# Constant matmuls of the opening regrouped in a two-layer attention kernel

## The edit

The runs of constant matmuls are 12 ahead of E, 1 ahead of N and 9 behind N before; they are 24, 1 and none after. Nothing else differs; the plan's lines break at other places.

```diff
 PE_PLAN = (
-    "Z12:O E:A0 Z1:O N:A0 Z9:O R1:A1 H:B0 P:T R2:B1 R3:C0 R0:C1 G2:B0 G1:B1 G0:C1 W:T S1.1:A S1.0:B V0:T S0.0:C "
-    "S0.1:A V1:O M1:T G3:B0 G4:B1 X1.1:A M0:T X1.0:C S3.0:B S2.0:A O1.1:O X0.0:C S2.1:B S3.1:A O1.0:O M2:T X0.1:C "
-    "T1:T X2.0:B O0.0:O O0.1:O X2.1:A T0:T O2.0:O M3:C0 K1:B K0:A X3.0:C S5.0:B S4.0:A O2.1:O X3.1:C T2:T O3.0:O "
+    "Z24:O E:A0 Z1:O N:A0 R1:A1 H:B0 P:T R2:B1 R3:C0 R0:C1 G2:B0 G1:B1 G0:C1 W:T S1.1:A S1.0:B V0:T S0.0:C S0.1:A "
+    "V1:O M1:T G3:B0 G4:B1 X1.1:A M0:T X1.0:C S3.0:B S2.0:A O1.1:O X0.0:C S2.1:B S3.1:A O1.0:O M2:T X0.1:C T1:T "
+    "X2.0:B O0.0:O O0.1:O X2.1:A T0:T O2.0:O M3:C0 K1:B K0:A X3.0:C S5.0:B S4.0:A O2.1:O X3.1:C T2:T O3.0:O "
     "O3.1:O M4:T K2:B M5:A0 T3:T X4.0:C X5.0:B S6.0:A K3:C O4.0:O S7.0:B M6:C0 S8.0:A T4:T O5.0:O M7:T X6.0:C "
```

## The computation

```python
# x: (8, 32, 32, 32) float32
h = group_norm(x, gamma, beta)            # 8 groups of 4 channels, eps 1e-3
q, k, v = h @ wq + bq, h @ wk + bk, h @ wv + bv
attn = softmax(q k^T * 32**-0.5)          # over all 1024 positions of the image
x = h + (attn @ v) @ wp + bp
# second layer
q, k, v = x @ Wf + bf, x @ Wg + bg, x @ Wh + bh     # q, k: 4 channels
x = gamma1 * (softmax(q k^T) @ v) + x
```

## Baseline

| What | Value |
|---|---|
| time, median of 3 (lowest, highest) | 62.12 us (61.72, 62.54) |
| profiled execution: its time, its span | 62.01 us, 60.2 us |
| TensorE busy, instructions | 54.1 us (90%), 470 |
| VectorE, ScalarE, GpSimd busy | 37.8, 31.2, 5.5 us |
| chain that ended last | PE 77%, DVE 8%, DMA 6% |
| mean granted TensorE clock of the cores | 0.998 to 1.000 |
| first constant matmul starts, all 8 cores | 1.10 us |

### One profiled run, no edit

One profiled execution on the slowest core, in us unless ns is written; L12 is line 12 of the kernel. 1 busy time (PEld: TensorE's weight loads), 2 busy tenths in 40 slices (PEclk: granted clock), 3 DMA queues, 4 the chain that ended last, 5 costly groups with the idle time before them and its releaser, 6 DMA issues.

```text
span 60.2 us, 1216 instructions; the slowest of 8 cores (55.7 to 60.2 us)
## 1 busy us (share of the span) xinstructions
PE 54.1 (90%) x470; PEld 41.1 (68%) x470; DVE 37.8 (63%) x103; ACT 31.2 (52%) x60; POOL 5.5 (9%) x17
## 2 busy tenths in 40 slices
PE   2986999999998999989999999959999999999820
PEld 2655567897996765869787788837475767777600
DVE  1482005367989898957095897598795992165730
ACT  2521042561329936286468472795339868877000
POOL 3890715000000000000000000000000000000000
PEclk9999999999999999999999999999999999999999
DMA  0541600000000000000000000000000000000000
GB/s 0 142 43 46 95 33 0 0 0 0 0 0 11 0 0 0 0 0 0 5 0 0 11 0 0 5 0 0 0 11 0 0 0 0 0 0 22 22 22 22
DMA packets 1245, 0.74 MB, mean 12 GB/s; under 512 B 662, under 2 KB 1240, under 8 KB 1240
## 3 DMA queue, kind: packets, MB, share of 16 engines
q1 hardware_dynamic: 1240, 0.67, 5.6%
HBM read 0.54 MB, written 0.13 MB: 11 GB/s over the span
## 4 chain that ended last, share of the span: by engine, by line
PE 77%; DVE 8%; DMA 6%; ACT 2%; issue 2%; SPq 1%; DVEq 0%
PE o_ps L351 30%; PE pair_b L351 14%; PE t_ps L351 12%; PE pair_c L351 11%; PE pair_a L351 10%; DMA pack_a<-pack_a_in 6%; DVE neg_max L351 4%; ACT probs L351 2%; DVE g_st L351 1%; DVE qs L351 1%; SPq L361 1%; ACT o_sb L351 0%; DVE out_sb L351 0%; DVE rec L351 0%; DVEq L167 0%
## 5 line engine op out<-in xcount | busy, mean ns | idle before, releaser
L351 ACT ACTIVATE probs<-pair_c 128x1024 f32<-128x1024 f32 x9 | 9.2, 1025 | 3.0 <-PE pair_c L351 2.7
L351 PE MATMUL o_ps<-probs,val 128*64 128x128 f32 x128 | 8.8, 279 | 0.0
L351 PE MATMUL o_ps<-probs,xv 128*64 128x128 f32 x128 | 8.3, 278 | 0.0
L351 PEld LDWEIGHTS o_ps<-probs,xv 128*64 128x64 f32 x128 | 6.8, 136 | 1.6 <-issue 1.4
L351 PEld LDWEIGHTS o_ps<-probs,val 128*64 128x64 f32 x128 | 6.8, 136 | 1.2 <-issue 0.6
L351 DVE TENSOR_REDUCE neg_max<-pair_a 128x1 fp32r<-128x1024 f32 (+1 forms) x6 | 7.3, 1219 | 0.5 <-PE pair_a L351 0.5
L351 ACT COPY o_sb<-o_ps 128x128 f32<-128x128 f32 x11 | 2.9, 267 | 7.9 <-PE o_ps L351 7.9
L351 DVE TENSOR_REDUCE neg_max<-pair_b 128x1 fp32r<-128x1024 f32 (+1 forms) x5 | 6.1, 1223 | 1.1 <-PE pair_b L351 1.1
L351 PE MATMUL o_ps<-const-bfloat16-1.0 128*128 128x256 bf16 x22 | 5.2, 412 | 1.1 <-PEq L950 1.1
L351 PEld LDWEIGHTS o_ps<-const-bfloat16-1.0 128*128 128x128 bf16 x22 | 3.3, 156 | 2.2 <-issue 1.1
L351 ACT ACTIVATE probs<-pair_a 128x1024 f32<-128x1024 f32 x4 | 4.1, 1026 | 0.5 <-PE pair_a L351 0.4
(11 more groups left out here) (128 smaller groups left out, 91.8 us busy)
## 6 DMA issues: line engine op xcount, KB each, us to landing
xq<-xq_in SPq DMA_DIRECT2D x1, 128.0 KB, 2.1
out<-out_sb SPq DMA_DIRECT2D x4, 32.0 KB, 1.5
pack_t<-pack_t_in SPq DMA_DIRECT2D x1, 123.5 KB, 2.9
pack_a<-pack_a_in SPq DMA_DIRECT2D x1, 97.0 KB, 3.4
ident<-ident_in SPq DMA_DIRECT2D x1, 64.0 KB, 1.9
pack_w<-pack_w_in SPq DMA_DIRECT2D x1, 60.5 KB
pack_w<-pack_w_in SPq DMA_DIRECT2D x1, 53.6 KB
```

The source lines that it names most:

```text
L351: made = operation(*operands, **options)
```

## Forecast, written ahead of the run

TensorE was taken as the bound (busy 90% of the span, 77% of the chain). Slowest core 56.5 + 0.5 = 57.0 us, plus 1.8 us gives 58.8 us, with late-rise allowance 59.0 us; range 58.0 to 61.6 us.

## Timing with the edit

New time over old: 0.9532, so faster.

The change makes the kernel faster: 59.23 us median of 4 runs (58.95 to 59.64) against 62.22 us (61.72 to 62.54, also 4 runs), a ratio of 0.9532 with a 95% interval of 0.9444 to 0.9620.

A forecast was written before the change was run, and what follows sets the result against it.

The forecast's parts named there:

- The clock rises on all eight: Opening of the kernel: with the pause for pack_a filled, TensorE's clock was expected to rise on all eight cores.
- The constants last to 6.6 us at the low rate; N starts at 5.7 to 6.6 us: Opening: 24 constants from 1.10 us at 0.23 us each; the averaging matmul starts at 5.7 to 6.6 instead of 4.13 us.
- From N to the end of rstd 1.54 us, and the scaled weights w_st done at 8.9 us at the latest: Behind N: rstd takes 1.54 us, two scalings 0.41 and 0.35 us, ending at 8.1 to 8.9 against 7.2 to 8.1 us.
- The nine constant matmuls behind N: 1.17 us, which give most of the later N back: Behind N: removing the nine matmuls saves 1.17 us and gives back most of the cost of N's later start.
- The slowest core: 56.5 + 0.5 = 57.0 us, the time 58.8 us, with an allowance 59.0 us: Whole kernel: slowest span 57.0 us, 3.2 us below 60.2 us; 1.8 us between span and time, some for a late rise.
- The strongest way to the other side: Around N: the clock fails to rise on one core, keeping about 62.3 us; no separate chance, within 2% got 0.16.

## Review

### Why the prediction was right, and what it had wrong

- **Main cause.** The kernel went from 62.22 to 59.23 us because TensorE's clock now rises early on all eight cores. Before, TensorE paused for 0.58 to 0.80 us on four cores, with the clock still low, ahead of N, the averaging matmul, which needs the DMA load pack_a. Those cores worked at half the rate until 13 to 15.7 us and had spans of 59.6 to 60.2 us, the others 55.7 to 56.5 us. The change runs 24 constant matmuls without a break, and all spans are 56.1 to 57.1 us. Two runs show it. With the same number of constant matmuls but a wait put back among them the kernel took 62.36 us, ratio 1.005; within that run a core that paused behind the rise had 57.4 us of span, and the one that paused ahead of it 60.0 us. With just four constant matmuls added to the kernel before, to fill the pause, and nothing removed, it took 58.69 to 59.00 us in three executions, ratio 0.950, and 62.18 us in a fourth, where two cores had long spans again.
- **"The clock rises on all eight."** It did in the traced execution, and no core of the four runs had a span over 57.4 us. The margin was thin: on three cores all 24 were at the low rate, and the rise came just as they ended at 6.38 us.
- **The constants last to 6.6 us at the low rate; N starts at 5.7 to 6.6 us.** They ended at 6.38 us at the latest, 0.213 us from one to the next: twelve took 2.72 us, and 24 took 5.28 us. (The 0.23 us used was a group's duration divided by nine, which spreads the first one's longer time over the others.) N started at 5.50 to 6.53 us.
- **From N to the end of rstd 1.54 us, and the scaled weights w_st done at 8.9 us at the latest.** rstd (GpSimd) ended 1.26 us behind the start of N on core 0 (6.53 to 7.79 us), since N takes 0.28 us at the high rate, where it took 0.56 us on the slow core from which 1.54 us was read. w_st was done at 8.77 us there.
- **The nine constant matmuls behind N: 1.17 us, which give most of the later N back.** This term was too large. With the 24 kept and the nine put back the kernel took 59.70 us, 0.5 us more than the change (the ranges overlap), and the first scores started 0.73 us later, not 1.17 us: without the nine TensorE waits 0.42 us for ScalarE's copy of x_st, with them 0.18 us. On core 0, N came 2.40 us later than before (6.53 against 4.13 us) and the first scores 1.43 us later (10.78 against 9.35 us), so less than half of the delay came back there.
- **The slowest core: 56.5 + 0.5 = 57.0 us, the time 58.8 us, with an allowance 59.0 us.** It was 57.1 us and 59.23 us. The 0.5 us fitted, but it had not been added up from the terms, and that is in part luck: the forecast had w_st done at 8.9 us against 8.1 us on the latest core without a pause, 0.8 us later, and measured it is 8.77 against 8.14 us, 0.63 us later. The step from the slowest span to the time, put at 1.8 us, was 1.7 to 2.3 us in the four executions.
- **What was left out.** The removal was costed only where the clock is high. On a core at the low rate the nine stand 1.6 us ahead of the first scores (13.15 against 11.53 us). With the removal alone (12 constants ahead of E, one ahead of N and none behind it) the kernel took 59.76 us, ratio 0.9675, though the first score pair was still at the low rate on the slowest core. So there is a second road to much of the same gain, and the two parts of the change are no sum: the addition alone gives a ratio of 0.9646, the removal alone 0.9675, both together 0.9532. They hide each other's worth, as the nine delay the first scores by 1.6 us at the low rate and by 0.7 us at the high one.
- **"The strongest way to the other side": the clock fails on one core, as N and the narrow work come too early.** It did not happen in the four runs of the change. The mechanism exists: with the removal alone, three cores that had no pause did not rise until about 10 us or later, and three that had risen fell back (granted clock 0.50 between 8 and 10 us on core 0).

### What to carry to other kernels

A metric that goes by the slowest core can be set by the one core on which a short wait falls at the wrong moment. Compare the duration of one and the same instruction between cores before explaining spans: here the first score pair took 0.74 us on one core and 1.20 us on another. If dummy matmuls are to lift the clock, let them leave no pause before it has risen on the latest core, and let them outlast the landing of the transfer on which the next real matmul waits. Here four in the right gap did as much as the whole change in three of four executions, and missed in one; the 24 missed in none of four. A cost read at the low clock and one read at the high clock are different terms, and two remedies for the same core need not add.

### What the runs showed of the hardware that was not expected

- A pause of TensorE matters by its place. In the traces of all kernels six cores paused for 0.58 to 1.12 us with the clock still low, and all six stayed at the low rate to about 13 us or longer. Four cores paused for 0.66 to 1.33 us just behind the rise and kept the high rate; a fifth, with 0.70 us and no constant matmuls behind N, kept it to about 7.4 us.
- Once missed, the early rise does not come soon, although TensorE is nearly always busy: on core 3 before, 4.93 of the 5 us from 5 to 10 us, still at the low rate at 13.15 us.
- The granted clock of the records does not show the low rate of the opening. On core 3 of the kernel before it reads 1.00 from 5 to 16 us, here in stretches (stretch, its length, busy time of PE, PEld, DVE, ACT and POOL, granted clock, DMA share, GB/s). Yet N takes 0.56 us and the first score pair 1.20 us in it, against 0.28 and 0.74 us on core 0 after the change:

```profile
5.00:10.00 5.00, 4.93 (x23) 3.55 (x25) 1.17 (x4) 1.13 (x4) 2.07 (x6) 1.00 0.22 38
10.00:16.00 6.00, 6.00 (x26) 5.14 (x24) 3.70 (x8) 2.23 (x8) 0.00 (x0) 1.00 0.00 0
```

  In the kernel with the removal alone, the column reads 0.50 where the clock fell after a rise, and 1.00 again on other cores that had not risen. So in this opening the durations decide, not the column.
